# Moving 125-partition tables as 112 and 13 partitions in a large graph kernel

**Profile.** How to read it: one execution, slowest core, us unless ns; L and a number is a source line. 1 busy time by engine, 2 the same in 40 slices (tenths; PEclk the granted TensorE clock), 3 DMA queues, 4 the chain that set the end, 5 groups by cost and what they waited for, 6 DMA issues and landing times. The chain is left out here.

```text
span 9020.2 us, 116817 instructions
## 1 busy us (share of the span) xinstructions
PE 5291.9 (59%) x23086; PEld 3678.4 (41%) x23146; DVE 4606.1 (51%) x12553; ACT 2123.5 (24%) x6536; POOL 4310.4 (48%) x4372
## 2 busy tenths in 40 slices
PE   2726677374778556886685443835545455455644
PEld 0104223273455434775473343723333333333433
DVE  8954565533663335876524434345545455454542
ACT  1012555242443212443234211300000000000221
POOL 4737664032773243662346500437667377575013
PEclk6968888686778658997885555967777777677877
DMA  0111332112331222221001000223333333333012
GB/s 11 4 35 8 90 89 69 57 48 79 105 104 27 68 65 67 84 85 30 11 17 9 7 0 0 78 88 105 97 103 105 71 105 105 95 105 96 8 57 89
DMA packets 318791, 557.97 MB, mean 62 GB/s; under 512 B 111730, under 2 KB 206452, under 8 KB 318196
## 3 DMA queue, kind: packets, MB, share of 16 engines
q0 software_dynamic: 190848, 444.00, 18.9%
q1 hardware_dynamic: 127732, 111.69, 3.8%
HBM read 483.88 MB, written 69.69 MB: 61 GB/s over the span
## 5 line engine op out<-in xcount | busy, mean ns | idle before, releaser
L496 PE MATMUL l_edges_psum<-l_edges_rows,l_edges_pick 128*125 128x256 f32 (+1 forms) x4160 | 1500.4, 524 | 1100.7 <-issue 668.3
L496 PEld LDWEIGHTS l_edges_psum<-l_edges_rows,l_edges_pick 128*125 128x125 f32 x4160 | 1022.7, 258 | 1527.3 <-issue 1119.5
L522 DVE TENSOR_TENSOR l_conv_sums<-l_conv_sums,l_edges_psum 125x257 f32 (+1 forms) x1664 | 702.3, 422 | 914.7 <-issue 513.1
L459 POOL DMA_INDIRECT l_edges_rows<-l_rows,l_edges_index x832 | 789.4, 949 | 459.5 <-issue 231.9
L459 POOL DMA_INDIRECT l_edges_rows<-l_table_edges,l_edges_index x832 | 788.8, 948 | 355.5 <-issue 244.0
L522 DVE TENSOR_TENSOR l_sums<-l_sums,l_edges_psum 125x512 f32 (+1 forms) x832 | 460.2, 553 | 379.4 <-issue 317.1
L198 POOL DMA_INDIRECT src_groups_record_slots<-src_groups_rec_s,src_groups_slot_s x400 | 519.2, 1298 | 232.9 <-issue 117.1
L1785 POOL DMA_INDIRECT l_edges_rows<-l_messages,l_edges_index x416 | 415.3, 998 | 333.1 <-ACT l_edges_index L1797 215.0
L496 PE MATMUL l_edges_psum<-l_edges_scaled,l_edges_pick 128*125 128x512 f32 x832 | 434.3, 677 | 194.1 <-DVE l_edges_pick L512 162.7
L459 POOL DMA_INDIRECT l_edges_rows<-l_table_nodes,l_edges_index x416 | 394.7, 949 | 245.1 <-issue 123.1
L459 POOL DMA_INDIRECT l_edges_rows<-l_table_mid,l_edges_index x416 | 394.7, 949 | 233.4 <-issue 121.5
(11 more groups left out here) (948 smaller groups left out, 11179.9 us busy)
## 6 DMA issues: line engine op xcount, KB each, us to landing
l_edges_rows<-l_rows,l_edges_index POOLq DMA_INDIRECT x832, 2.7
l_edges_rows<-l_table_edges,l_edges_index POOLq DMA_INDIRECT x832, 2.8
l0f_e_w<-in_L_ffn_W SPq DMA_DIRECT2D x16, 512.0 KB, 9.9
l_edges_rows<-l_messages,l_edges_index POOLq DMA_INDIRECT x416, 2.7
l_edges_rows<-l_table_nodes,l_edges_index POOLq DMA_INDIRECT x416
l_edges_rows<-l_table_mid,l_edges_index POOLq DMA_INDIRECT x416, 2.8
src_groups_record_slots<-src_groups_rec_s,src_groups_slot_s POOLq DMA_INDIRECT x400, 2.6
l_rows<-l_norm_out_s SPq DMA_DIRECT2D x50, 125.0 KB
```

The source lines that it names most:

```text
L459: nc.gpsimd.indirect_dma_start(out=rows[:, j, k, 0:D], out_offset=None, in_=table, in_offset=bass.IndirectOffsetOnAxis(ap=index[:, j, k:k ...
L496: ins = nc.tensor.matmul(psum[0:TP, j % NP, k, 0:W], pick[:, j % 4, k, :], source, start=True, stop=True)
L522: v.tensor_tensor(total, total, psum[0:TP, j % NP, k, 0:W].unsqueeze(1), ALU.add)
```

**Starting point.**

| | before |
|---|---|
| median of 3 | 9032.87 us |
| profiled execution, device time | 9021.96 us |
| its span | 9020.2 us |
| TensorE busy | 5291.9 us (59%) |
| VectorE busy | 4606.1 us (51%) |
| GpSimd busy | 4310.4 us (48%) |
| ScalarE busy | 2123.5 us (24%) |
| q1, transfers issued by SyncE | 127732 packets, 111.69 MB |
| q0, transfers issued by GpSimd | 190848 packets, 444.00 MB |
| wait for `out` to be stored, at the end | 28.0 us |
| the maxima's block, seen by the idle queue of SyncE | 676.5 us |

**Task.**

```python
# weighted sum over edges (layer 0), plain sums (layers 1 and 3), maxima (layer 2)
jax.ops.segment_sum(val[:, None] * h[src], dst, num_segments=3125)
m = jax.ops.segment_max(messages, dst, num_segments=3125)
# normalisation ahead of each part, then x = x + part(norm(x))
(x - mean) / sqrt(var + 1e-5)
# routed experts: each node takes its top answers, weighted by gates
x = x + gate[k] * answer[k]
```

**Modification.** Each transfer of a whole node table, each piece that `combine` reads, and each row tile that a normalisation stores is made as two: partitions 0 to 111, and 112 to 124. The waits count two transfers. Of the 25 source rounds, 16, 3, 3 and 3 now run beside the destination grouping, the target grouping, and the two blocks of layer 0's attention (13, 3, 4 and 5 before). The steps and ones from which the breaks of the maxima are made are bf16 in place of float32, so that this product is a bf16 one.

```diff
...
                 if table is not None and not (isinstance(t, int) and t < U):
-                    dve.wait_ge(rows_stored[j], (t - j) * 16 // U if isinstance(t, int) else (t - j) // U * 16)
+                    dve.wait_ge(rows_stored[j], (t - j) * 32 // U if isinstance(t, int) else (t - j) // U * 32)
                 v.tensor_scalar(out_s[:, j, :], src[:, bass.ds(t, 1), :], scale[:, bass.ds(t, 1)], mean[:, bass.ds(t, 1)],
...
                 sp.wait_ge(rows_done, t + 1)
-                sp.dma_start(table[at(t), :], out_s[:, j, :]).then_inc(rows_stored[j], 16)
+                sp.dma_start(table[bass.ds(t * TP, 112), :], out_s[0:112, j, :]).then_inc(rows_stored[j], 16)
+                sp.dma_start(table[bass.ds(t * TP + 112, 13), :], out_s[112:TP, j, :]).then_inc(rows_stored[j], 16)
 
...
                 for j in range(U):
-                    sp.wait_ge(rows_stored[j], 16 * (NT // U))
+                    sp.wait_ge(rows_stored[j], 32 * (NT // U))
 
...
                     first = k * N + i * U * TP
-                    sp.dma_start(answer[:, k, i * U:(i + 1) * U, :], across(answers[first:first + U * TP, :])).then_inc(landed[k][i], 16)
+                    for mine, rows in in_parts(answer[:, k, i * U:(i + 1) * U, :], across(answers[first:first + U * TP, :])):
+                        sp.dma_start(mine, rows).then_inc(landed[k][i], 16)
 
...
                 for k in range(top):
-                    dve.wait_ge(landed[k][i], 16)
+                    dve.wait_ge(landed[k][i], 32)
                     for t in range(i * U, (i + 1) * U):
...
         last = sb("last", [128, ET_MAIN])
-        step = sb("step", [128, 128])
+        step, ones_b = sb("step", [128, 128]), sb("ones_b", [128, 128], BF16)
         next_row = sb("next_row", [128, 128])
         below, above = sb("below", [128, 1]), sb("above", [128, 1])
-        steps = sb("steps", [128, 2, K, 128])
+        steps = sb("steps", [128, 2, K, 128], BF16)
         break_s = sb("break_s", [128, 2, K, 128])
...
                 reuse(pe, breaks_moved, q, j, 1, NB)
-                nc.tensor.matmul(break_p[:], core.ones[:], steps[:, j % 2, :, :].rearrange("p k e -> p (k e)"),
+                nc.tensor.matmul(break_p[:], ones_b[:], steps[:, j % 2, :, :].rearrange("p k e -> p (k e)"),
                                  start=True, stop=True).then_inc(breaks_made, 1)
...
             v.memset(best[:], -FAR)
+            v.memset(ones_b[:], 1.0)
             v.tensor_scalar(key[:], records[:, 0:ET_MAIN, 1], 1.0, None, ALU.add)
...
 
+def in_parts(first, second):
+
+    return [(first[0:112], second[0:112]), (first[112:TP], second[112:TP])]
+
+
 def wide(row, width=D):
...
                      (w["L0_mix_bk"], w["L0_mix_bv"]), w["L0_mix_bo"], True, "add",
-                     beside=(Scatters(src_groups, 4), lambda: Scatters(src_groups, 5)))
+                     beside=(Scatters(src_groups, 3), lambda: Scatters(src_groups, 3)))
     assert src_groups.done == src_groups.rounds
...
             project(core, "l2_project", [x_t], [(0, weight, 0, True, True)], 2 * D, evacuate)
-            small_rows(core, "l2_store", lambda dve, call: None, [(across(table), message[:])])
+            small_rows(core, "l2_store", lambda dve, call: None, in_parts(across(table), message[:]))
         best = sb("best", [TP, NT, D])
...
 
-            small_rows(core, "l2f_rate", rate, [(across(table), row[:])], [
+            small_rows(core, "l2f_rate", rate, in_parts(across(table), row[:]), [
                 (to_src[:], spread(w["L2_ffn_att_src"].rearrange("a c -> (a c)"))),
...
                     if s == 0 or k == 0:
-                        small_rows(core, f"l3_shares{k}_{s}", shares, [(across(edges_table), sums[:, :, 0:D])] if s == 0 else ())
+                        small_rows(core, f"l3_shares{k}_{s}", shares, in_parts(across(edges_table), sums[:, :, 0:D]) if s == 0 else ())
                 turn_rows(core, f"l3_turn{k}", sums[:, :, 0:D], sums_t, out_share)
...
             loads = [(weight[:], halves(w[f"L3_gnn_W{k + 1}"])), (bias[:], spread(w[f"L3_gnn_b{k + 1}"]))]
-            loads.append((slope[:], spread(w["L3_gnn_a"])) if k == 0 else (mid[:], across(nodes_table)))
+            loads += [(slope[:], spread(w["L3_gnn_a"]))] if k == 0 else in_parts(mid, across(nodes_table))
             project(core, f"l3_conv{k}", [sums_t], [(0, weight, 0, True, True)], D, evacuate, loads)
             if k == 0:
-                small_rows(core, "l3_store", lambda dve, call: None, [(across(mid_table), mid[:])])
+                small_rows(core, "l3_store", lambda dve, call: None, in_parts(across(mid_table), mid))
     clear_semaphores(core)
...
         src_groups.prepare(w["src"], w["dst"], [w["edge_weight"], w["edge_weight_n2"]])
-        dst_groups.prepare(w["dst"], w["src"], [], Scatters(src_groups, 13))
+        dst_groups.prepare(w["dst"], w["src"], [], Scatters(src_groups, 16))
         gat_groups.prepare(w["L2_ffn_edge_index"][1], w["L2_ffn_edge_index"][0], [], Scatters(src_groups, 3))
...
         x_t = core.keep("x_t", [128, KC, N])
-        small_rows(core, "load_x", lambda dve, call: None, (), [(core.x[:], across(w["x"]))])
+        small_rows(core, "load_x", lambda dve, call: None, (), in_parts(core.x, across(w["x"])))
         clear_semaphores(core)
...
             layer3_ffn(core, w, x_t, sb("rows", [TP, NT, D]), spare)
-        small_rows(core, "store_x", lambda dve, call: None, [(across(out), core.x[:])])
+        small_rows(core, "store_x", lambda dve, call: None, in_parts(across(out), core.x))
 
...
```

**Forecast.** Transfers were taken to bound the kernel where the change matters most, on about five and a half of 16 DMA engines. The terms gave 287 us less, a little lost in other waits: 8755 us, range 8690 to 8835.

**Effect.** Faster: a run takes 2.2% less time than it did.

The kernel after takes 8834.12 us, median of four runs (8826.06 to 8844.39), beside 9029.82 us for the kernel before, median of its four. The ratio is 0.9784, 95% interval 0.9772 to 0.9795: 196 us less. The profiled execution has a span of 8824.3 us (9020.2 before).

The account below looks back on a forecast made before the run.

Parts of the forecast that it names:

- how many DMA engines share a transfer: All cut transfers: 125 partitions are dealt to 5 of 16 DMA engines, 112 to 16, at some 22 GB/s each.
- Tables: Seven whole-table transfers alone in their blocks: each needs 11 us in place of 27.8, so 115 us less.
- Combines: Four combines: transfers three times as fast fall under VectorE's own work; 26 us less in three, 14 in one, 92 together.
- Normalisations: Seven norms where VectorE waits about 13 us each for stored rows: 7 us less each, 50 us together.
- the turning on TensorE: In the normalisations: the next limit once stored rows arrive faster, so only 7 us of about 13 counted per norm.
- Maxima: Block of the maxima: TensorE's shorter product saves 20 us, as most of VectorE's idle time is its own issue.
- Scatters: Source scatters: 20 us overrun beside the destination grouping, 24 us saved in the first attention block; near a draw, 5 us less.
- The small store of the attention's rows: Store of the attention's rows, cut in two like the others: 5 us less.

**Why the prediction was right in its main point, and where it was wrong.**

Forecast were 8755 us, range 8690 to 8835, and faster; measured were 8834.12 us (9029.82 before), at the very edge of the range. Of 287 us that were counted, 196 came.

**Main cause of the 196 us: how many DMA engines share a transfer. Right.** The prediction read from a DMA share of 0.34 at 120 GB/s that a transfer over 125 partitions is dealt to about five of 16 engines, and one over 112 to all. After the change the last store runs at a share of 1.05 and 354 GB/s, the load of x at 1.10 and 261 GB/s. The seven whole tables and the four combines together take 197 us less. With the cut moved from 112 to 115, again two transfers each, the share was 0.34 at 121 GB/s and the kernel took 9037.0 us, beside 9024.26 for the kernel before on the same chip: the whole gain hangs on the cut. The Trainium skill, page "DMA: Bandwidth & Descriptors", section "Why a DMA increments its semaphore by 16 and not by 1", says that the largest number up to 16 that divides the slowest dimension of both sides is taken, which is 5 for 125 and 115, 16 for 112 and 15 for 120. The trace agrees for the first three. With the cut at 120 the share was 0.86 to 0.87 in the last store and 1.03 in the load of x, which rules out five engines but does not single out 15.

**Tables: 115 us forecast, 98.5 measured.** The step was a table in 11 us in place of 27.8, worked out from 22 GB/s for each engine and 2 us of latency (a gain of 16.8, counted as 16.5). The last table took 12.8 us (issue 5.6 and wait 7.2) in place of 28.3. The mis-sized term was the rate of 22 GB/s for every engine. It held for the store at its steady rate; but the first 4 us of the store ran at 245 GB/s, and the 13 partitions' issue was held for 5.2 us and came behind the rest. It did not hold for the two loads among the seven tables: at 261 GB/s an engine moves 16 GB/s, and they gained 12.4 and 12.3 us where the five stores gained 14.0 to 15.6.

**Combines: 92 us forecast, 98.9 measured. The amount was right, the step behind it was not.** The prediction had the transfers three times as fast, so that they fall under VectorE's own work. They became 2.2 times as fast (265 GB/s, after 120), and still set the pace, by a little: VectorE works for 2.07 us on each group of five tiles, then waits 0.3 to 0.6 us for the next, and the DMA share stays at 1.1 meanwhile. The gain is what the rate alone gives: 6.4 MB take 53 us at 120 GB/s and 25 at 260, 29 less (an estimate), and a combine with two answers took 28.1 to 29.2 us less. VectorE's wait fell from 51.4 to 21.6 us in one of them; 12.8 of the 21.6 us pass before its first transfer is issued. That VectorE's pace and that of the transfers lie so close together (2.1 and 2.5 us for a group) is luck.

**Normalisations: 50 us forecast, next to nothing measured. This step failed.** The prediction took the turning on TensorE for the next limit. The next limit was made by the change itself: a second issue per tile on SyncE. Before, a tile's 125 KB took some 1.1 us on five engines (an estimate, from the 3.2 MB of a whole table in 27.8 us); after, its two issues of 0.32 us and what lies around them took 1.08 us. SyncE, which before the change had waited for VectorE at 23 of the 25 tiles of the normalisation before layer 0's experts, now waited at two: it had become the limit. The 25 pieces of that normalisation began over 24.1 us before and 23.2 after; two others changed by -1.6 and +1.3 us. With a single store of 112 rows per tile, the 13 others stored un-normalised in one transfer per block, its pieces began over 15.0 us in place of 23.2, and the kernel took 8769.5 us. By the start times of SyncE's transfers all seven took some 80 us less there, 11 each, so the turning on TensorE would have left more than the 7 us counted for each.

**Maxima: 20 us less forecast, 13.8 us more measured. This step had the wrong sign.** The prediction counted a shorter product on TensorE as time saved, where TensorE sometimes held up VectorE. The product did get shorter (0.38 us in place of 1.10 per batch), and TensorE was busy for 512 of 645 us in place of 556 of 630. But its granted clock went from 1.00 to 0.95 as a mean: in stretches it fell to 0.50, the level of 1.2 GHz (in one, after TensorE had been busy for 1.22 of 3 us), the product for the breaks took up to 0.63 us there in place of 0.38, and VectorE waited 24.3 us for TensorE before one of its pieces where it had waited 10.6. With the product back in float32 the clock was 1.00 and the block 678.2 us; with the bf16 product made three times over the clock was 0.97 and the block 683.4 us, against 690.3. So about half of the loss is shown to come from the missing work and not from the type of the numbers, by one profile of each kernel. Whether the rest does too is not shown: the three products take 90.9 us in all, the float32 product 117.4. The Trainium skill, page "TensorE: Matmul & The Clock Gate", section "What's actually happening", puts it that "the default state is throttled, and activity releases the throttle"; the trace agrees in so far as the two added products raised the clock from 0.95 to 0.97. In the time of the whole kernel the difference is not resolved (ratios 0.9775 and 0.9784 with overlapping intervals); it is shown in the block's length in the profiles.

**Scatters: 5 us less forecast, some 7 measured (an estimate). Right (24 less 20 is 4, counted as 5).** The overrun beside the destination grouping was forecast at 20 us and was 22. The round taken out of the first attention block was forecast to give 24 us; that block took 88.5 us in place of 113.2, and between 87.3 and 88.5 in every kernel with the new shares. The second block got 13.2 us shorter, but its clock was 0.94 in place of 0.86; two kernels with the same shares and a clock of 0.85 took only 4.5 us less than before. So some 9 of the 37.9 us by which layer 0's attention got shorter belong to the clock of this profile and not to the change. With the old shares put back alone the kernel took 8835.48 us, as with the new ones: 7 us are too few for the times to show.

**The small store of the attention's rows: 5 us forecast.** Its issue and wait went from 10.1 to 6.4 us. Layer 2, where it lies, nevertheless took 4.9 us more: the whole of this lies in its attention, where nothing was changed and the clock was 0.82 in place of 0.85 as a mean (with the product for the breaks in float32 it was 0.86 there, and the stretch 5.9 us shorter than in the kernel after).

Against the forecast, the normalisations lack 49 us, the maxima 34, the tables 16 and layer 2 with the small store 10, while the combines, the groupings and layer 0's attention give 18 back: 91 us less than the 287 counted. That the time still lies in the range, by less than 1 us, is luck: the errors of the steps add up to a third of the forecast gain.

**What to carry to other kernels.**

Where a transfer moves a table over a partition count like 125, which only small numbers divide, look at the DMA share of a window in which nothing else runs: 0.34 with the queue full meant here that two thirds of the engines stood still, and cutting off a part so that the rest is a multiple of 16 brought them in. Size the gain by direction: the store became three times as fast here (354 GB/s), the loads 2.2 times (261 to 265 GB/s). Before doing it to small transfers in a loop, compare the loop's period with what its issues cost the issuing engine: here a second issue of 0.32 us plus 0.2 us per tile took back all that the faster transfer gave. And before making TensorE's work smaller in a block that another engine bounds, ask whether its clock stays up without that work: here the block got 13.8 us longer.

**What was not expected of the hardware.**

A share near 1 isn't full rate. With the cut at 112 the last store ran at a share of 1.05 and 354 GB/s, but the load of x and the last combine's loads at 1.10 to 1.13 and only 261 to 265. With the cut at 120 the last store ran at 0.86 to 0.87 and 204 to 228 GB/s, the load of x at 1.03 and 206. With five engines store and load had been alike, 0.34 and 120 GB/s. Divided by 16 engines and by the share that is 21 to 22 GB/s for each engine at work in the store with the cut at 112 and with five engines, and 12 to 17 in the others. No run tells why.

An issue can hold SyncE for long: the second part of a table was issued after 5.2 us with 16 engines at work on the first, 8.6 us with the cut at 120, and 20.5 us with five engines.

The second attention block of layer 0 ran at very different clocks in kernels that have the same products there. The same 120 us of that block, after and then with the cut at 120:

```profile
770.00:890.00 120.00, 71.85 (x450) 63.39 (x450) 56.88 (x176) 34.87 (x100) 59.80 (x48) 0.94 0.08 10
```

```profile
773.00:893.00 120.00, 86.08 (x312) 75.36 (x312) 41.07 (x119) 24.40 (x71) 60.18 (x48) 0.50 0.08 10
```

450 products at a clock of 0.94, 312 at 0.50. From the block's first product to the first scaled edge rows it was 128 us in one and 170 us in the other. Over the eight profiles the clock of this stretch was 0.86 before and 0.94, 0.85, 0.50, 0.94, 0.85, 0.73 and 0.54 in the others. No change that was made accounts for it (0.94, 0.85, 0.50 and 0.73 stand in kernels whose scatters are shared out alike), and it is as large as several of the terms above; a single profile can't settle a term of 20 us in that block.
